# Part of the causal mask moved into spare contraction rows of the attention scores

## The edit

Rows 75 to 127 of kst hold an identity pattern (row r is 1 at key r) and the same rows of qst hold the mask of key r against every query, both loaded once before the first step, as constants. The score products of diagonal blocks contract over all 128 rows and so add the mask of keys 75 to 127; the mask product covers keys (or, in the transposed chunk, queries) 0 to 74. Where one score product covered a diagonal block and a full block, it is split into one over 128 rows and one over fewer. As the products for the maxima now run over rows 72 to 74 too, a transfer of zeros is written to these rows of qst for each batch and group, ahead of the parts.

```diff
-        qst = two("qst", [ROWS, H * S], bf16)
-        kst = two("kst", [ROWS, H * S], bf16)
+        qst = two("qst", [P, H * S], bf16)
+        kst = two("kst", [P, H * S], bf16)
...
-        NW, NLATE, FIRST, LAST = 9, 19, -2, B + 3
+        NW, NLATE, FIRST, LAST = 9, 23, -2, B + 3
...
                 cols = slice(g * HG * S, (g + 1) * HG * S)
+                sp.dma_start(qst[p][STACK:ROWS, cols].bitcast(u32), dram["no_max"]).then_inc(qk_spread[g], 16)
                 for a in range(PARTS):
...
             for t_ in kst:
                 act.dma_start(t_[STACK:ROWS, :].bitcast(u32), dram["ones_k"]).then_inc(late_loaded, 16)
+                act.dma_start(t_[ROWS:P, :].bitcast(u32), dram["mask_k"]).then_inc(late_loaded, 16)
+            for t_ in qst:
+                act.dma_start(t_[ROWS:P, :].bitcast(u32), dram["mask_q"]).then_inc(late_loaded, 16)
...
-                    pe.wait_ge(qk_spread[g], 2 * PARTS * 16 * (b + 1))
+                    pe.wait_ge(qk_spread[g], (2 * PARTS + 1) * 16 * (b + 1))
...
-                    mm(bank[:, i * w:(i + 1) * w], qst[p][0:STACK, col + t * P:col + (t + 1) * P],
-                             kst[p][0:STACK, col:col + w], start=(i == 0), stop=False)
-                mm(v[:, :, t * P:(t + 1) * P], ident16[:, :], mask16[:, 0:1, :].broadcast_to((P, nh, P)),
+                    q = slice(col + t * P, col + (t + 1) * P)
+                    if t == 1:
+                        mm(bank[:, i * w:i * w + P], qst[p][0:STACK, q], kst[p][0:STACK, col:col + P],
+                           start=(i == 0), stop=False)
+                    mm(bank[:, i * w + t * P:(i + 1) * w], qst[p][:, q], kst[p][:, q],
+                       start=(i == 0 and t == 0), stop=False)
+                mm(v[:, :, t * P:t * P + ROWS], ident16[:, :], mask16[:, 0:1, 0:ROWS].broadcast_to((P, nh, ROWS)),
                    start=False).then_inc(max_filled, 1)
...
-                    mm(bank[:, i * w:(i + 1) * w], kst[p][:, col + kt * P:col + (kt + 1) * P],
-                       qst[p][:, col + kt * P:col + S], start=(i == 0), stop=False)
-                mm(v[:, :, 0:P], ident16[:, :], mask16[:, 1:2, :].broadcast_to((P, nh, P)),
+                    k = slice(col + kt * P, col + (kt + 1) * P)
+                    mm(bank[:, i * w:i * w + P], kst[p][:, k], qst[p][:, k], start=(i == 0), stop=False)
+                    if kt == 0:
+                        mm(bank[:, i * w + P:(i + 1) * w], kst[p][0:ROWS, k], qst[p][0:ROWS, col + P:col + S],
+                           start=False, stop=False)
+                mm(v[:, :, 0:ROWS], ident16[:, :], mask16[:, 1:2, 0:ROWS].broadcast_to((P, nh, ROWS)),
                    start=False).then_inc(exp_filled, 1)
...
+    key, place = np.arange(ROWS, P)[:, None], np.arange(P)[None, :]
+    mask_q, mask_k = np.where(key > place, MASKED, 0.0).astype(f), (key == place).astype(f)
...
+            "mask_q": pairs(mask_q), "mask_k": pairs(mask_k), "no_max": np.zeros((PARTS, HG * S // 2), np.uint32)}
```

More of the change, by code:

```diff
@@ L1499, in constants @@
         pool4[np.arange(P), t, (t * P + np.arange(P)) // (S // L)] = L / S
+    pairs = lambda a: np.ascontiguousarray(np.tile(((a.view(np.uint32) + 0x8000) >> 16).astype(np.uint16), (1, H * T))
+                                           ).view(np.uint32)
+    key, place = np.arange(ROWS, P)[:, None], np.arange(P)[None, :]
+    mask_q, mask_k = np.where(key > place, MASKED, 0.0).astype(f), (key == place).astype(f)
     every = lambda v: np.broadcast_to(np.asarray(v, f)[None, :], (P, len(v)))
@@ L1504, in constants @@
             "rope_c": rope_c, "rope_s": rope_s, "ones_k": np.full((PARTS, H * S // 2), 0x3F803F80, np.uint32),
-            "part_row": np.eye(PARTS, dtype=f)}
+            "part_row": np.eye(PARTS, dtype=f),
+            "mask_q": pairs(mask_q), "mask_k": pairs(mask_k), "no_max": np.zeros((PARTS, HG * S // 2), np.uint32)}
 def kernel(**inputs):
```

## The computation

```python
q = apply_rope(q)
k = apply_rope(k)
scores = jnp.einsum('bhqd,bhkd->bhqk', q, k) / np.sqrt(HEAD_DIM)
causal = jnp.tril(jnp.ones((t, t), dtype=bool))
scores = jnp.where(causal, scores, -jnp.inf)
attn = jax.nn.softmax(scores, axis=-1)
out = jnp.einsum('bhqk,bhkd->bhqd', attn, v)
```

## Where the time went without the edit

| | |
|---|---|
| median of three runs | 606.77 us (605.08 to 607.53) |
| profiled execution, its own time | 608.05 us |
| its span in the profile | 606.2 us |
| granted TensorE clock, mean | 0.88 |
| busy: TensorE, weight loads, VectorE, ScalarE, GpSimd | 83%, 59%, 61%, 49%, 48% |
| chain that ended last: TensorE, VectorE, issue | 56%, 15%, 15% |
| products with the mask: 192 for maxima, 192 for exponentials | 68.1 us and 65.8 us busy |
| score products: 512 for maxima, 512 for exponentials | 83.6 us and 82.5 us busy |

### Profiler output for the unedited kernel

How to read it: one execution, slowest core, us unless ns; L and a number is a source line. 1 busy time by engine, 2 the same in 40 slices (tenths; PEclk the granted TensorE clock), 3 DMA queues, 4 the chain that set the end, 5 groups by cost and what they waited for, 6 DMA issues and landing times.

```text
span 606.2 us, 13976 instructions
## 1 busy us (share of the span) xinstructions
PE 501.9 (83%) x4085; PEld 357.8 (59%) x4085; DVE 372.5 (61%) x1217; ACT 299.0 (49%) x802; POOL 290.1 (48%) x446
## 2 busy tenths in 40 slices
PE   0676798998989898969898989889898871699992
PEld 0345565565656666646665656656575540699992
DVE  5216667857676676657676667675757734366661
ACT  1232456646455555545554555564554441477771
POOL 3336424445555454435444454544542233188885
PEclk9999799969798897878796979796979995699996
DMA  5031513304051422231322223140505041233320
GB/s 141 0 88 36 113 53 82 109 26 122 21 124 41 103 61 82 63 83 58 85 73 76 80 66 104 42 124 16 121 14 124 19 167 61 62 91 96 98 83 19
DMA packets 42104, 45.86 MB, mean 76 GB/s; under 512 B 8679, under 2 KB 35372, under 8 KB 41778
## 3 DMA queue, kind: packets, MB, share of 16 engines
q1 hardware_dynamic: 36636, 37.32, 23.9%
q0 software_dynamic: 2656, 6.31, 3.0%
q10 hardware_dynamic: 2748, 1.43, 0.9%
HBM read 29.29 MB, written 15.55 MB: 74 GB/s over the span
## 4 chain that ended last, share of the span: by engine, by line
PE 56%; DVE 15%; issue 15%; POOL 5%; DMA 4%; DVEq 2%; ACT 2%; SPq 1%; POOLq 0%; ACTq 0%
PE m L1145 16%; PE ps_max L1145 13%; PE ps_exp L1145 10%; PE ps_pv L1145 7%; DVE xn L829 3%; DMA by_expert<-rows,slot_u 2%; DVE nmax L865 2%; DVE lat L843 2%; POOL out L585 2%; PE m L1172 1%; PE m L1254 1%; PE m L1309 1%; POOL part L457 1%; PE m L1191 1%; PE m L1152 1%
## 5 line engine op out<-in xcount | busy, mean ns | idle before, releaser
L865 DVE TENSOR_REDUCE nmax<-ps_max 128x2 f32<-128x512 f32 (+1 forms) x192 | 132.2, 690 | 107.9 <-PE ps_max L1145 106.5
L652 ACT ACTIVATE prob<-ps_exp 128x512 f32<-128x512 f32 x192 | 114.4, 596 | 104.9 <-PE ps_exp L1145 103.4
L1145 PE MATMUL ps_max<-kst,qst 72*128 72x256 bf16 (+1 forms) x512 | 83.6, 273 | 0.5 <-DMA kst<-k_parts 0.5
L1145 PE MATMUL ps_exp<-qst,kst 75*128 75x128 bf16 (+1 forms) x512 | 82.5, 268 | 0.6 <-DMA qst<-mT 0.6
L1145 PE MATMUL ps_pv<-prob,vals 128*32 128x128 f32 (+1 forms) x1024 | 72.4, 357 | 0.0
L1145 PE MATMUL ps_max<-mask,ident 128*128 128x256 bf16 (+1 forms) x192 | 68.1, 354 | 0.0
L1145 PE MATMUL ps_exp<-mask,ident 128*128 128x256 bf16 (+1 forms) x192 | 65.8, 343 | 0.0
L457 POOL TENSOR_TENSOR yln<-ybase,mhalf 128x2 f32<-128x2 f32 x16 | 11.5, 720 | 110.8 <-DVE ybase L836 110.8
L1145 PEld LDWEIGHTS ps_exp<-qst,kst 75*128 75x128 bf16 x512 | 49.5, 108 | 17.2 <-issue 7.6
L1145 PEld LDWEIGHTS ps_max<-kst,qst 72*128 72x128 bf16 x512 | 48.4, 113 | 8.5 <-issue 4.0
L530 POOL DMA_INDIRECT by_expert<-rows,slot_u x32 | 33.6, 1050 | 35.9 <-DVE slot_u L949 28.4
(11 more groups left out here) (177 smaller groups left out, 1079.0 us busy)
## 6 DMA issues: line engine op xcount, KB each, us to landing
qst<-q_parts SPq DMA_DIRECT2D x96, 96.0 KB
kst<-k_parts SPq DMA_DIRECT2D x96, 96.0 KB
tile_in<-by_expert SPq DMA_DIRECT2D x35, 128.5 KB, 2.1
q_parts<-part SPq DMA_DIRECT2D x16, 192.0 KB
k_parts<-part SPq DMA_DIRECT2D x16, 192.0 KB
x_in<-in_x SPq DMA_DIRECT2D x16, 128.0 KB, 2.2
q_parts<-part SPq DMA_DIRECT2D x16, 128.0 KB
prob<-in_w SPq DMA_DIRECT2D x2, 1024.0 KB, 4.8
```

Of the source, the lines that this page charges most:

```text
L652: act.activation(dst, src, ACT.Exp).then_inc(exp_ready, 1)
L865: dve.tensor_reduce(dst, src, axis=AX.X, op=ALU.max, negate=True).then_inc(max_read, 1)
L1145: return pe.matmul(o_, lhsT, rhs, start=start, stop=stop)
```

## Forecast, written ahead of the run

TensorE was taken to carry most of the chain that ended last in the attention steps, with VectorE sharing it. The sum was 606.8 - 20 (steps) + 5 (loads) + 0.5 (zero rows), about 592 us, range 583 to 605.

## Timing with the edit

Change in run time: +6.9%.

The changed kernel takes 647.61 us (median of four runs, 645.44 to 652.09) against 606.69 us: a ratio of 1.0687, 95% interval 1.0621 to 1.0753, so 41 us slower. 592 us had been forecast, with 605 us as the upper end. The profiled execution took 652.09 us, its span is 650.2 us against 606.2 us.

The account below looks back on a forecast made before the run.

Parts of the forecast that it names:

- The step that failed: At the start: four loads of 53 rows, 1.74 MB, end near 20 us, delaying TensorE's first transposes by 5 us.
- strongest rival: VectorE waits in each step lengthen by all TensorE saves, start costs 7 us: 613 us; chance of slower 0.12.
- The gain in the steps: In the sixteen attention steps: fewer mask columns save 1.64 us a batch, 26 us in all, 20 us counted.
- The split of the score products: In the attention steps: 32 split products of 128 columns per batch, four taking 0.23 us against 0.22 us, nearly free.
- The zero transfers: In each step: writing the zero rows adds a small transfer with slack, 0.5 us in all.

## Looking back

### Why the prediction was wrong

**The main cause: four loads of 53 rows that run on one DMA engine, ahead of everything.** The changed kernel is 41 us slower because TensorE's first transposes start at 79.2 us in place of 15.2 us. They wait for VectorE, and VectorE waits for all late loads, the last of which are the four loads of constants with 53 rows of 8 KB each. These loads moved 27 GB/s and took 6.3% of the time of 16 DMA engines, as much as one engine has, for the whole of the wait. The kernel before with nothing but these loads added took 671.7 us, 64.3 us of it at the start. The changed kernel with the same bytes to the same rows in loads of 48 and 5 rows took 594.6 us, 53 us less, and 1.6% less than the kernel before (ratio 0.9841, 0.9780 to 0.9902). So it is the shape of the loads, not their bytes, their target or the rest of the change.

The Trainium skill, DMA: Bandwidth & Descriptors, section "Why a DMA increments its semaphore by 16 and not by 1", says that a load issued from this queue uses the largest number of engines up to 16 that divides the slowest dimension of both sides; by that rule 53 rows, a prime, get one engine and 48 rows get 16. The traces agree, with 6.3% of 16 engines at 53 rows and all of them (a share of 1.02) at 48. The same page gives about 27 GiB/s (29 GB/s) for one engine; 27 GB/s was measured.

**The step that failed.** The prediction saw that the loads join those that VectorE awaits and that all of their delay lies on the path. It priced them by a load of 1 MB that took 4.8 us, 218 GB/s, and came to 5 us. That load has 128 rows; the price of a load was carried over by its bytes alone, and its number of rows was not asked about. The term was 64 us. Its strongest rival had 7 us for the start, so the range missed the result too. Even spread over the engines, as loads of 48 and 5 rows, they cost 10 us (first transposes at 25.3 us), twice the term: with all engines busy they moved 155 GB/s and not 218.

**The gain in the steps came out at the size forecast, 20 us, but partly by luck.** 1.64 us a batch had been reckoned from the mask columns, 26 us for sixteen batches, and three quarters of it counted. The changed kernel is 19.9 us shorter from the first to the last transpose of lat, the latent of keys and values, of which each step transposes one pair. At a granted clock of 0.87 to 0.88 a step went from 28.0 to 27.05 us, 1.0 us in place of 1.64 us. First a step of the kernel before, then two of the changed kernel (us; busy of the five engines; at the end granted clock, DMA share, GB/s):

```profile
151.72:179.75 28.03, 25.66 (x218) 17.27 (x219) 19.57 (x66) 15.11 (x39) 14.16 (x21) 0.88 0.31 78
```

```profile
237.73:264.78 27.05, 24.45 (x250) 18.25 (x251) 19.71 (x65) 14.98 (x39) 14.08 (x21) 0.87 0.33 83
375.16:402.18 27.02, 24.43 (x250) 18.60 (x251) 19.63 (x65) 14.98 (x39) 14.08 (x21) 0.88 0.32 81
```

TensorE's busy time fell by 1.2 us a step, less than the 1.64 us reckoned; part of the rest went into its waits for VectorE: that for xn, the normalised x, grew from 3.9 to 6.3 us and that for lat from 38.1 to 39.7 us over the run. Nor did all sixteen batches gain. The first two of the fifteen intervals from one transpose of lat to the next saved 0.0 and 0.4 us, and the stretch behind the last, which holds 59 of the 384 mask products, took 167.0 us in both kernels. Thirteen intervals of 1.0 us make 13 us of the 20.

The other 6 to 7 us are clock. Before, five of the later steps had a granted clock of 0.83 to 0.84, four of 29.2 to 29.5 us and one of 31.4 us; after, these five saved 2.1 to 2.5 us each, and the steps from the fifth on all stand at 0.87 to 0.88. The prediction had no term for that. The parts do not add up either: the narrower mask product alone, at a mean clock of 0.855, saved 7 to 9 us (ratio 0.9856), the split products alone saved nothing (0.9990), the split products with the zero transfers nothing (0.9975), and a start 64 us later changed no step. The split products over 128 rows with the full mask product and loads of 48 and 5 rows had steps at 0.94 and 1.00 and made up for 10 us of later start. Two things set that kernel apart from those that gained nothing: the products over all 128 rows, and the start 10 us later, with a first interval 3.2 us shorter before any score product ran. No run separates the two. The changed kernel and the one with loads of 48 and 5 rows differ in the start alone, and from the fifth interval on the first has no step above 0.88 and the second two, at 0.92 and 0.93 (one execution each), which speaks for the start; one step at 1.00 also stood in a kernel with neither. What keeps the clock up stays open.

**What held.** The split of the score products was called nearly free: alone it measured 605.7 us against 607.0 us of the kernel before in the same session, no difference clear of noise. The zero transfers were given 0.5 us: with them the kernel with split products took 606.1 us against 606.4 us, nothing that can be measured. With the loads priced rightly the sum would have been 606.8 - 20 + 64 + 0.5 = 651 us, against 647.6 us measured.

### What to carry to other kernels

Price a load by the engines that it runs on, not by its bytes: take the duration of a load with the same number of rows, and where a tile has an awkward number of rows (53), cut the load into a large part that divides by 16 and a small rest; here that took 54 of the 64 us away. Look at the share of the 16 engines that a queue's packets take; 6.3% is one engine.
Before adding constants to the loads ahead of the first step, look at what waits for the count that they raise: here one semaphore held all late loads, and 64 us of loads stood in front of everything, though the first score products, which need them, come 37 us after the first transposes (51.9 against 15.2 us before the change). No run gave these loads a semaphore of their own, so what that would bring is not shown.
Where TensorE's clock falls after a wait in every step, compare steps of equal granted clock before a gain or a loss is put down to instructions.

### What the runs showed of the hardware that was not expected

The loads of 53 rows x 8 KB moved 27 GB/s, the same bytes in loads of 48 and 5 rows 155 GB/s while all engines were busy. That is 5.7 times the rate and not 16 times: by an estimate from these two rates a row of 8 KB took its engine 0.30 us when one was at work and 0.85 us when all 16 were. The issues are not free either: the third and fourth of the four loads held the ScalarE queue for 12.2 and 14.2 us, where the issues of the other loads took 0.2 to 0.6 us, so ScalarE's first operation behind them came at 37.5 us.

After the wait for lat of some 2.1 to 2.3 us TensorE ran at 1.2 GHz for a while in nearly every step (256 mask columns took 0.21 us there and 0.11 us elsewhere), and the lengths of a step fall into few values: with the full mask product 25.3 us (granted clock 1.00), 26.5 (0.94), 28.0 (0.88) and 29.3 us (0.83 to 0.84). The difference from one to the next, 1.2 to 1.5 us, is more than the 1.0 us that the missing mask columns saved. The wait ahead of a step did not decide which value it took: 2.14 us stood ahead of steps at 0.84, 0.88, 0.94 and 1.00.

The recorded clock is not the pace everywhere: in the first interval between two transposes of lat the same products took TensorE 14.6 us in the kernel before and 11.1 us in the kernels with loads of 48 and 5 rows, with 1.00 on record in both.
